# Cross-attention over a context: five of eight turned context tiles loaded from memory, and the query preparation reordered

## What was changed

A host-side copy of the context in turned layout, `ctxT`, is an input. Tiles 0 to 2 are turned by TensorE as before, through three banks rather than four; for tiles 3 to 7 the turned context is loaded by DMA, 2 MB a tile, two of these tiles at first into `WR`. The scores have two banks, and the turning of the previous tile's probabilities stands between the two halves of a tile's scores. The four projection weights are loaded in two pairs. In `phase_queries` the tokens are loaded in four pieces between the pieces of Wq and Wk and normalised in halves, the folds' banks are others, tokens 0 to 3 are turned straight after the fold, and the bias columns and the turning of tokens 4 to 7 stand between the products of the first half.

```diff
+                def load_ctxT(sp, t, dst, slot):
+                    for b in range(2):
+                        sp.dma_start(dst[:, b, :, :],
+                                     a["ctxT"][2 * t + b].rearrange("p c k n -> p c (k n)")
+                                     ).then_inc(ctxT_loaded[slot], 16)
...
-    m1_banks = bank[0], bank[1], bank[4], bank[5]
+    m1_banks = bank[0:4]
+    QT_ORDER = 3, 2, 0, 1
...
+                sp.dma_start(X[:, 2 * c:2 * c + 2, :],
+                             a["x"][2 * c * P:(2 * c + 2) * P].rearrange("(t p) d -> p t d", p=P)
+                             ).then_inc(x_loaded[c], 16)
                 if c == 0:
                     sp.dma_start(cols[:, :, :], a["xcols"]).then_inc(bias_loaded, 16)
                     sp.dma_start(bfc[:, :], a["xbfc"].broadcast_to([P, D])).then_inc(bias_loaded, 16)
-            sp.dma_start(X[:, :, :], a["x"].rearrange("(t p) d -> p t d", p=P)).then_inc(x_loaded, 16)
...
             pe.wait_ge(ident_ready, 5)
-            pe.wait_ge(m1_ready, NC)
 
             def turn(t):
                 pe.wait_ge(xn_ready, t + 1)
-                if t == 3:
-                    pe.wait_ge(c_ready, 1)
+                if t == 4:
+                    pe.wait_ge(qcol_ready, 1)
+                if t == 5:
+                    pe.wait_ge(u_ready, 1)
                 if t >= 4:
                     pe.wait_ge(xnT_ready, t - 3)
                 transposes(pe, bank[4 + t % 4], xn[:, t, :], NC).then_inc(xnT_turned, 1)
 
+            def columns():
+                pe.wait_ge(shares_read, 2)
+                for m in range(NC):
+                    last = pe.matmul(bank[4][:, m:m + 1], U[:, m * P:(m + 1) * P], part_sum[:, 0:1],
+                                     start=True, stop=True)
+                last.then_inc(qcol_done, 1)
+                pe.matmul(bank[5][:, :], part_sum[:, :], prod[:, :], start=True, stop=True).then_inc(u_done, 1)
+
             for t in range(4):
                 turn(t)
-            pe.wait_ge(shares_read, 2)
-            for m in range(NC):
-                last = pe.matmul(bank[3][:, m:m + 1], U[:, m * P:(m + 1) * P], part_sum[:, 0:1], start=True, stop=True)
-            last.then_inc(qcol_done, 1)
-            pe.matmul(bank[2][:, :], part_sum[:, :], prod[:, :], start=True, stop=True).then_inc(u_done, 1)
-            for t in range(4, T):
-                turn(t)
-
-            pe.wait_ge(u_ready, 1)
-            pe.wait_ge(qcol_ready, 1)
+            pe.wait_ge(spread_ready, 3 * NC)
+            pe.wait_ge(m1_ready, 1)
+            shares(bank[0], 1, Wq).then_inc(fold_done, 1)
+            pe.wait_ge(m1_ready, 2)
+            shares(bank[1], 0, Wk).then_inc(fold_done, 1)
+            pe.wait_ge(m1_ready, 3)
+            for c in range(NC):
+                last = pe.matmul(bank[2][:, 0:2], spread[:, 1, c, :], spread[:, 0, c, 0:2],
+                                 start=(c == 0), stop=(c == NC - 1))
+            last.then_inc(fold_done, 1)
+            pe.wait_ge(m1_ready, NC)
+
             for half in range(2):
                 pe.wait_ge(xnT_ready, 4 * (half + 1))
                 there = slice(512 * half, 512 * half + 512)
-                for m in range(NC):
+                for pos, m in enumerate(QT_ORDER):
                     if half:
-                        pe.wait_ge(qt_read[m % 2], m // 2 + 1)
-                    if half and m == 2:
+                        pe.wait_ge(qt_read[m % 2], pos // 2 + 1)
+                    elif m == 2:
+                        columns()
+                        pe.wait_ge(c_ready, 1)
+                    elif m == 0:
+                        for t in range(4, T):
+                            turn(t)
+                    if half and m == 0:
                         pe.wait_ge(shares_read, 3)
                         pe.matmul(bank[4][:, :], part_sum[:, :], prod[:, :], start=True, stop=True
...
-            act.wait_ge(mv_ready, T)
             act.wait_ge(ident_ready, 4)
-            act.activation(std[:, :], mv[:, :, 1], ACT.Sqrt, bias=eps[:, :]).then_inc(std_ready, 1)
+            for half in range(2):
+                act.wait_ge(mv_ready, 4 * (half + 1))
+                act.activation(std[:, 4 * half:4 * half + 4], mv[:, 4 * half:4 * half + 4, 1], ACT.Sqrt, bias=eps[:, :]
+                               ).then_inc(std_ready, 1)
...
+            def statistics(c):
+                dve.wait_ge(x_loaded[c], 16)
+                for t in (2 * c, 2 * c + 1):
+                    dve.bn_stats(stats[:, t, :], X[:, t, :]).then_inc(stats_ready, 1)
+                for t in (2 * c, 2 * c + 1):
+                    dve.wait_ge(stats_ready, t + 1)
+                    dve.bn_aggr(mv[:, t, :], stats[:, t, :]).then_inc(mv_ready, 1)
+
+            def normalize(half):
+                these = slice(4 * half, 4 * half + 4)
+                dve.wait_ge(std_ready, half + 1)
+                dve.reciprocal(rstd[:, these], std[:, these]).then_inc(rstd_ready, 1)
+                dve.wait_ge(rstd_ready, half + 1)
+                for t in range(4 * half, 4 * half + 4):
+                    dve.tensor_scalar(xn[:, t, :], X[:, t, :], mv[:, t, 0:1], rstd[:, t:t + 1],
+                                      ALU.subtract, ALU.mult).then_inc(xn_ready, 1)
...
+            statistics(1)
+            normalize(0)
+            statistics(2)
+            statistics(3)
+            normalize(1)
             for i in range(NC):
                 dve.wait_ge(m1_hi_ready, i + 1)
                 dve.tensor_tensor(M1_lo[:, i, :], m1_banks[i][:, :], M1_hi[:, i, :].bitcast(F32), ALU.subtract
                                   ).then_inc(m1_ready, 1)
-            dve.wait_ge(fold_done, NC + 1)
-            dve.tensor_copy(prod[:, :], bank[2][:, :]).then_inc(shares_read, 1)
-            dve.wait_ge(fold_done, NC + 2)
-            dve.tensor_copy(U[:, :], bank[3][:, :]).then_inc(shares_read, 1)
-            dve.wait_ge(fold_done, NC + 3)
-            dve.tensor_copy(const[:, :], bank[7][:, 0:1]).then_inc(c_ready, 1)
...
+
+            for t in range(4):
+                low_part(t)
+            dve.wait_ge(fold_done, NC + 1)
+            dve.tensor_copy(prod[:, :], bank[0][:, :]).then_inc(shares_read, 1)
+            dve.wait_ge(fold_done, NC + 2)
+            dve.tensor_copy(U[:, :], bank[1][:, :]).then_inc(shares_read, 1)
+            dve.wait_ge(fold_done, NC + 3)
+            dve.tensor_copy(const[:, :], bank[2][:, 0:1]).then_inc(c_ready, 1)
+            dve.wait_ge(qcol_done, 1)
+            dve.tensor_copy(qcol[:, :], bank[4][:, 0:NC]).then_inc(qcol_ready, 1)
+            dve.wait_ge(u_done, 1)
+            dve.tensor_copy(U[:, :], bank[5][:, :]).then_inc(u_ready, 1)
+            for t in range(4, T):
+                low_part(t)
...
+    TURNED = 3
+    turned_pool = [sb(f"ctxT{u}", [P, 2, NC, KEYS]) for u in range(2)]
+    loaded_pool = [over(f"ctxTw{u}", [P, 2, NC, KEYS], "WR", u, F32) for u in range(2)]
+    ctxT = [turned_pool[0], turned_pool[1], turned_pool[0],
+            loaded_pool[0], loaded_pool[1], turned_pool[1], turned_pool[0], loaded_pool[0]]
+    SLOT = [None, None, None, 0, 1, 2, 3, 0]
...
-    turn_banks, s_bank, p_bank, o_bank, at_bank = bank[0:4], bank[4], bank[5], bank[6], bank[7]
+    NTB = 3
+    turn_banks, s_banks, p_bank, o_bank, at_bank = bank[0:NTB], bank[3:5], bank[5], bank[6], bank[7]
...
-            for t in range(3, T):
-                sp.wait_ge(pv_done, t - 2)
-                load_ctx(sp, t)
-            load_projection_weights(sp)
+            load_ctxT(sp, 3, ctxT[3], SLOT[3])
+            load_ctxT(sp, 4, ctxT[4], SLOT[4])
+            sp.wait_ge(pv_done, 1)
+            load_ctx(sp, 3)
+            sp.wait_ge(scores_done, 2)
+            load_ctxT(sp, 5, ctxT[5], SLOT[5])
+            sp.wait_ge(pv_done, 2)
+            load_ctx(sp, 4)
+            sp.wait_ge(scores_done, 3)
+            load_ctxT(sp, 6, ctxT[6], SLOT[6])
+            sp.wait_ge(pv_done, 3)
+            load_ctx(sp, 5)
+            sp.wait_ge(scores_done, 4)
+            load_ctxT(sp, 7, ctxT[7], SLOT[7])
+            sp.wait_ge(pv_done, 4)
+            load_ctx(sp, 6)
+            sp.wait_ge(pv_done, 5)
+            load_ctx(sp, 7)
+            sp.wait_ge(scores_done, 5)
+            load_projection_weights(sp, (2, 3))
+            sp.wait_ge(scores_done, T)
+            load_projection_weights(sp, (0, 1))
...
+                    b, c, j = i // NC, i % NC, NB * t + i
+                    if j >= NTB:
+                        pe.wait_ge(turned_read[(j - NTB) % 2], (j - NTB) // 2 + 1)
                     for k in range(KB):
-                        last = pe.transpose(turn_banks[i % 4][:, k * P:(k + 1) * P],
+                        last = pe.transpose(turn_banks[j % NTB][:, k * P:(k + 1) * P],
...
-            def scores(t):
-                if t:
-                    pe.wait_ge(sm_ready, t)
-                for e in range(2):
-                    pe.wait_ge(turned_read[e], 4 * (t + 1))
```

(115 more changed lines are left out.)

## The program it belongs to

```python
def _L0_xattn_ref(query, key, key_mask, Wq, bq, Wk, bk, Wfc, bfc):
    q = query @ Wq.T + bq
    c = (key @ Wk.T + bk).reshape(bs, timesteps, 2, dim)
    k = c[:, :, 0]
    v = c[:, :, 1]
    scores = jnp.einsum('bqd,bkd->bqk', q, k)
    scores = jnp.where(key_mask[:, None, :], -jnp.inf, scores)
    attn = jax.nn.softmax(scores, axis=-1)
    out = jnp.einsum('bqk,bkd->bqd', attn, v)
    out = out @ Wfc.T + bfc
    return out
...
x = x + _L0_xattn_ref(_layernorm(x, axis=-1), ctx_1024, mask_BxS2_bk0, ...)
x = x + _L0_attn_ref(_layernorm(x, axis=-1), ...)
x = x + _L0_ffn_ref(_layernorm(x, axis=-1), ...)
```

## Where the time went without the edit

| | |
|---|---|
| three timed runs | 545.55, 542.62, 545.5 us |
| the profiled execution's own time | 540.38 us |
| its span in the trace | 538.5 us |
| granted TensorE clock, mean of the span | 0.946 of full |
| TensorE busy, share of the span | 479.6 us, 89% |
| VectorE, ScalarE, GpSimd busy | 277.3, 190.5, 168.4 us |
| DMA | 62.52 MB, mean 116 GB/s |
| first and last start of a score matmul (L558) | 79.2 and 160.2 us |

### Its profile

How to read it: one execution, slowest core, us unless ns; L and a number is a source line. 1 busy time by engine, 2 the same in 40 slices (tenths; PEclk the granted TensorE clock), 3 DMA queues, 4 the chain that set the end, 5 groups by cost and what they waited for, 6 DMA issues and landing times. The chain is left out here.

```text
span 538.5 us, 9651 instructions
## 1 busy us (share of the span) xinstructions
PE 479.6 (89%) x3880; PEld 343.8 (64%) x3880; DVE 277.3 (51%) x579; ACT 190.5 (35%) x383; POOL 168.4 (31%) x148
## 2 busy tenths in 40 slices
PE   6689989999996999988998968969797778999997
PEld 3277765566552688776877857847585556874444
DVE  1775124454342885433134678747966784006555
ACT  0143142344332452433141034464224576324342
POOL 0002543322200343705200034325763451007773
PEclk9859999999999699997998989896999799999999
DMA  7990000445580500009327458208000401500111
GB/s 272 316 405 2 1 0 1 156 189 218 213 319 5 172 0 1 1 3 341 128 80 280 110 192 235 50 16 345 32 2 0 158 0 34 193 9 21 41 40 60
DMA packets 21741, 62.52 MB, mean 116 GB/s; under 512 B 2112, under 2 KB 3648, under 8 KB 19520
## 3 DMA queue, kind: packets, MB, share of 16 engines
q1 hardware_dynamic: 21696, 61.90, 33.2%
HBM read 50.35 MB, written 11.53 MB: 115 GB/s over the span
## 5 line engine op out<-in xcount | busy, mean ns | idle before, releaser
L1639 POOL TENSOR_TENSOR so_lo<-so,so_hi 128x512 fp32r<-128x512 f32 x28 | 35.2, 1291 | 45.8 <-ACT so_hi L1717 45.8
L1730 DVE TENSOR_TENSOR so<-bank,M 128x512 f32<-128x512 f32 x32 | 22.1, 692 | 38.7 <-PE bank L1674 35.5
L1072 POOL TENSOR_TENSOR sc<-sc,hsmax 128x512 f32<-128x512 f32 x16 | 16.7, 1043 | 77.8 <-DVE hsmax L1162 77.8
L547 PEld LDWEIGHTS bank<-ident,ctx 128*128 128x128 f32 x256 | 27.8, 141 | 8.2 <-issue 7.0
L547 PE MATMUL bank<-ident,ctx 128*128 128x128 f32 x256 | 30.1, 275 | 1.6 <-PEq L268 0.9
L606 DVE COPY ctxT<-bank 128x512 f32<-128x512 f32 x32 | 21.9, 688 | 17.5 <-PE bank L547 17.2
L1717 ACT ACTIVATE so_hi<-so 128x512 fp32r<-128x512 f32 x32 | 20.2, 633 | 30.1 <-DVE so L1730 25.5
L531 POOL TENSOR_SCALAR mask_bias<-mask 128x512 f32<-128x512 uint8 x8 | 11.9, 1490 | 59.1 <-DVE sm L612 45.2
L558 PE MATMUL bank<-ctxT,QT 128*64 128x512 f32 x128 | 29.2, 598 | 1.1 <-ACT ctxT L641 1.1
L575 PE MATMUL bank<-ctx,probT 128*64 128x512 f32 x128 | 28.9, 593 | 0.7 <-ACT probT L651 0.7
L1662 PE MATMUL bank<-SI,WR 128*128 128x256 f32 x128 | 27.9, 380 | 1.4 <-PEq L1475 1.4
(11 more groups left out here) (241 smaller groups left out, 1122.6 us busy)
## 6 DMA issues: line engine op xcount, KB each, us to landing
ctx<-in_ctx SPq DMA_DIRECT2D x16, 1024.0 KB, 7.0
scr_c2p<-qp SPq DMA_DIRECT2D x8, 576.0 KB, 7.1
scr_p2c<-qp SPq DMA_DIRECT2D x8, 576.0 KB, 6.4
c2p<-scr_c2p SPq DMA_DIRECT2D x8, 512.0 KB, 4.2
p2c<-scr_p2c SPq DMA_DIRECT2D x16, 256.0 KB, 5.3
WR<-in_w SPq DMA_DIRECT2D x1, 4096.0 KB, 15.9
X<-in_x SPq DMA_DIRECT2D x1, 2048.0 KB, 11.1
AT<-in_w SPq DMA_DIRECT2D x1, 2048.0 KB, 10.2
```

Of the source, the lines that this page charges most:

```text
L547: last = pe.transpose(turn_banks[i % 4][:, k * P:(k + 1) * P], ctx[t % 3][:, b, k, c * P:(c + 1) * P], ident[:, :])
L1072: pool.tensor_tensor(pairs, pairs, smax[t % 2][:, 8 * k:8 * k + 8].unsqueeze(2).broadcast_to([P, 8, S]), ALU.subtract).then_inc(shifted, 1)
L1639: eng.tensor_tensor(so_lo[n % NSO][:, :], so[n % NSO][:, :], so_hi[n % NSO][:, :].bitcast(F32), ALU.subtract).then_inc(ready, 1)
L1730: dve.tensor_tensor(so[n % NSO][:, :], bank[g][:, :], b2x[:, g, :], ALU.add).then_inc(so_ready, 1)
```

## A guess before measuring

TensorE was taken to set the pace in both changed stages. From 545.5 us, 18.8 us for turning less 1 us for banks plus 8 us for queries, 26 us off, gave 519.5 us, range 511 to 529.

## Measured

The edit saved 3.3% of the run time.

| | before | after |
|---|---|---|
| median of the timed runs | 544.06 us (4 runs, 541.62 to 545.55) | 523.11 us (4 runs, 521.62 to 524.61) |
| ratio after to before | | 0.9665, 95% interval 0.9617 to 0.9713 |
| the profiled execution's own time | 540.38 us | 524.61 us |
| its span in the trace | 538.5 us | 522.8 us |
| TensorE busy | 479.6 us | 464.9 us |

The kernel became 3.35% faster, by the ratio 18.2 us (544.06 x 0.0335; the interval is 15.6 to 20.8 us). The two medians taken alone are 20.95 us apart. The profiled executions differ by 15.7 us in span, less than that: the one of before (540.38 us) was faster than all four timed ones, the one of after was the slowest of its four.

A forecast was written before the change was run, and what follows sets the result against it.

The forecast's parts named there:

- Five tiles are no longer turned, 18.8 us off: Context stage: 160 transposes at 118 ns each leave TensorE's path, 18.8 us off.
- about 1 us of small transposes: Context stage, loaded tile: small transposes take about 1 us beside 3.65 us scores and 3.6 us attending, some 8.3 us.
- The three banks cost 1 us: Context stage: turning through three banks gives back 1 us of the gain.
- DMA keeps up: Context stage: 4.2 MB a tile takes 10.2 us, yet later pieces land at least 4 us before use.
- The query stage gives 8 us: Query stage: 6.3 us idle plus 3.9 us of half clock saved, less about 2 us of waits, net 8 us.
- Turning straight after the fold fills the gap: Query stage: turning the first tokens right after the fold fills TensorE's 6.3 us idle time; 10.2 us with the clock.
- The rival, loads that fall behind: Context stage: five tiles wait for data at some 200 GB/s, 21 us each, about 555 us; chance of slower 0.02.

## Looking back

### Why the prediction was right in direction and range, and too high in its gain

The main cause of the outcome is that TensorE no longer turns five of the eight context tiles, in a stage where it is the engine that sets the pace (busy 93.6 of 100.1 us before). With this turning put back into the changed kernel, its results unread and no copies made, the context stage went from 86.3 to 105.3 us and the kernel from 523.11 to 542.05 us, ratio to the kernel before 0.9953 (0.9908 to 0.9997). The new context stage alone gave 528.51 us (ratio 0.9699), the new query stage alone 539.95 us (ratio 0.9899), and both 523.11 us (0.9665).

The forecast was 519.5 us: 18.8 us off the context stage less 1 us for its banks, and 8 us off the query stage. In the profiles the two stages give 13.8 and 6.0 us.

Point by point:

- **Five tiles are no longer turned, 18.8 us off: the mechanism is right, the size too high.** The loaded tile was forecast at some 8.3 us and takes 8.34. The tile of before takes 11.54 us, so five tiles give 16.0 us; the forecast's own 8.3 us would have given 16.2 and not 18.8. The 118 ns of one transpose were the group's busy time by its count (30.1 us by 256), and the busy times of neighbouring groups overlap: by starts turning took 3.54 us of a tile, 17.7 us for five. The other 1.7 us went to the new order. That the turning cost 19.0 us when it was put back, close to the 18.8, is partly luck: in the new order the turning stands alone and brings a round trip between shapes of its own (next point), in the old one it shares its round trip with the small transposes, and taking it away saves none.
- **The step that failed: "about 1 us of small transposes", taken as though the new order cost nothing.** It was priced by the rows of the old order, where the small transposes stand next to the large turning. The change puts them between matmuls of another shape, and each way in and out costs. A tile of before goes once from 128x128 transposes to 128x64 matmuls and back. A loaded tile of after does so twice, and its gain is 3.20 us where the turning took 3.54, 0.34 us less. With the turning put back in the new order it does so three times and takes 12.13 us, and with the same work in TensorE's old order 11.53 us, so a round trip more is 0.3 us (0.6 by 2). The Trainium skill, page TensorEngine Tiling (Array Packing), section Key Properties, says that a change of the tiling mode drains TensorE. The rows agree as far as they go, with 0.3 us for a round trip, while a group of four transposes between products of its own 128x128 shape costs 0.50 us in all, against 0.68 us between 128x64 ones. A run that changes the shape alone was not made. Whether the new order is still worth it for the loaded tiles, where it gives the softmax time, was not tried.
- **The new order over the whole stage: put at nothing.** With the turning put back it cost 3.9 us (105.28 against 101.34 us): 3.0 us in the five tiles; 2.1 us ahead of them, about half of it the waiting of the scores for the last copies of a turned tile, since nothing stands between the turning and the scores any more; less 1.2 us that it gains at the stage's end.
- **The three banks cost 1 us: right for the banks.** With four banks for the turning and one for the scores the stage was 1.3 us shorter (one run), and with TensorE's old work and order but three banks it was 1.2 us longer than before (one run). All that lies outside the loaded tiles became 2.2 us longer, and the other 0.9 us is the order.
- **DMA keeps up: right.** The stage moved 293 GB/s on average and 148 before. No score matmul waited for a loaded tile. The five loaded tiles of the changed kernel take 8.34 us each at 250 to 425 GB/s.
- **The query stage gives 8 us: too much.** The forecast was 10.2 us off, 6.3 of a gap that is filled and 3.9 of half clock that goes, less 2 us for waits and for a fold held up by the token pieces. Behind the fold (the products of Wq and Wk that make M1) both came nearly as forecast: TensorE's busy time fell by 3.8 us (47.88 to 44.04), with the granted clock at 1.00 of full throughout (2.4 GHz), and the gap of 6.3 us became waits of 0.39, 1.27 and 0.89 us for M1's low parts, the tokens' low parts and a copied-out bank of QT. What was sized too small is what is given back: 2.55 us of such waits, and 1.6 us by which the fold ended later (19.59 us before, 21.18 after), 4.1 us instead of 2. How much of the 1.6 us is the token pieces stays open: the old query stage, with no pieces between, ended its fold at 19.59 us in one execution and at 20.77 us in another. The 3.9 us were read from one execution too; in that other one the clock was back at full some 4 us earlier and the stage 2 us shorter.
- **"Turning straight after the fold fills the gap": only half of the mechanism.** With the tokens loaded behind the weights the turning still followed the fold at once, and TensorE then stood 5.3 us for M1's low parts, with the context starting at 75.4 us. What fills the gap is that VectorE does statistics and normalising under the fold (10.9 us busy before 21.2 us; before the change 5.9 us in the first 20), and that needs the tokens early.
- **The rival, loads that fall behind, about 555 us: it did not happen.** Its price doesn't follow from its own numbers either: five tiles of 21 us instead of 8.3 are 63 us more, some 583 us.

In sum the terms make 25.8 us and the two stages give 19.8: 2.8 us are missing in the loaded tiles, 1.2 us in the rest of the context stage and 2 us in the query stage. The measured 18.2 us (15.6 to 20.8) agree with the 19.8. The stages behind take 363.7 to 370.0 us in the eight profiles with the same code, so what single profiles show there is no effect of the change.

### What to carry to other kernels

Work taken off the engine that sets the pace comes off the time, and putting it back unread is a clean way to show it. Take its price from start to start, not from its busy time, and price the rest of the loop in its new order, not in the old one: here each switch between transposes and matmuls of another tile shape cost some 0.15 us (an estimate, half of the 0.3 us of a round trip), and small groups scattered between large ones pay it each time. When an engine idles for a result, look at what stands in front of that result in the other engine's queue: here it was the loads' order that let VectorE clear its queue in time.

### What the runs showed that I had not expected

A round trip between 128x128 and 128x64 work on TensorE cost about 0.3 us, at a granted clock of 1.00: 12.13 against 11.53 us for a tile with two round trips more, both with the context loaded. The same query code, behind 6.3 and 5.4 us of idle time, stayed at half the clock until about 38 us in one execution and until about 33 us in another. DMA at 293 GB/s on average over the stage, and at 425 GB/s during one tile, did not slow a tile by a measurable amount.
